# Expert rows transposed by DMA instead of by TensorE and VectorE

**Profile.** One profiled execution on the slowest core, in us unless ns is written; L12 is line 12 of the kernel. 1 busy time (PEld: TensorE's weight loads), 2 busy tenths in 40 slices (PEclk: granted clock), 3 DMA queues, 4 the chain that ended last, 5 costly groups with the idle time before them and its releaser, 6 DMA issues. The chain is left out here.

```text
span 1380.0 us, 46862 instructions
## 1 busy us (share of the span) xinstructions
PE 1255.9 (91%) x19717; PEld 955.6 (69%) x19717; DVE 1040.5 (75%) x4313; ACT 624.2 (45%) x1923; POOL 215.9 (16%) x174
## 2 busy tenths in 40 slices
PE   6799999149999999999999999749999999999996
PEld 3344444028888888988888888635776876867865
DVE  7667999956888888888888888755667567567562
ACT  0256936624555545554555543313444444344442
POOL 0000000000000000000000000042535545455323
PEclk9899999669999999999999999659999999999998
DMA  6000000022000000000000002152526455355213
GB/s 214 7 1 1 0 1 1 0 85 68 23 27 27 23 27 27 27 23 27 27 27 27 23 23 80 51 146 61 113 40 120 87 68 124 42 110 120 33 20 35
DMA packets 59346, 68.42 MB, mean 50 GB/s; under 512 B 10368, under 2 KB 51712, under 8 KB 58880
## 3 DMA queue, kind: packets, MB, share of 16 engines
q0 software_dynamic: 15360, 21.31, 10.3%
q1 hardware_dynamic: 41936, 41.77, 9.5%
q10 hardware_dynamic: 1840, 2.36, 0.5%
HBM read 44.97 MB, written 20.45 MB: 47 GB/s over the span
## 5 line engine op out<-in xcount | busy, mean ns | idle before, releaser
L1318 PE MATMUL ex_ps_f<-all_shared,all_ewh_fc 128*128 128x512 f16 (+1 forms) x768 | 207.3, 347 | 0.5 <-DVE all_shared L1391 0.5
L1263 POOL DMA_INDIRECT ex_got<-state_rows,all_gidx x80 | 86.7, 1084 | 641.1 <-POOLq L1112 617.0
L346 PE MATMUL gu_ps_p<-all_x0h,all_shared 128*128 128x512 f16 x576 | 173.4, 383 | 6.9 <-DVE all_x0l L448 6.9
L1333 PE MATMUL ex_ps_y<-all_ewh_pj,ex_Gl 128*128 128x256 f16 x640 | 174.4, 273 | 0.0
L1333 PE MATMUL ex_ps_y<-all_ewh_pj,ex_Gh 128*128 128x256 f16 x640 | 174.4, 273 | 0.0
L1333 PE MATMUL ex_ps_y<-all_ewl_pj,ex_Gh 128*128 128x256 f16 x640 | 174.4, 273 | 0.0
L1362 ACT ACTIVATE ex_gel<-ex_ps_f,all_fcb 128x512 f32<-128x512 f32 (+1 forms) x192 | 118.1, 616 | 116.3 <-PE ex_ps_f L1318 116.3
L1274 POOL DMA_INDIRECT out_dram<-ex_y,all_sidx x80 | 125.0, 1563 | 222.4 <-ACT ex_y L1375 220.2
L826 PE MATMUL gru_ps_d<-gru_qh,all_shared 128*128 128x128 f16 x672 | 148.4, 221 | 0.0
L1318 PE MATMUL ex_ps_f<-all_shared,all_ewl_fc 128*128 128x512 f16 (+1 forms) x384 | 133.4, 347 | 0.0
L953 ACT ACTIVATE gru_r<-gru_ps_g 128x32 f32<-128x32 f32 x256 | 50.6, 198 | 161.1 <-PE gru_ps_g L812 161.1
(11 more groups left out here) (220 smaller groups left out, 4003.8 us busy)
## 6 DMA issues: line engine op xcount, KB each, us to landing
all_wst_fc<-in_c_fc_dram SPq DMA_DIRECT2D x8, 1024.0 KB, 6.3
all_wst_pj<-in_c_proj_dram SPq DMA_DIRECT2D x8, 1024.0 KB, 10.7
state_rows<-gru_rows SPq DMA_DIRECT2D x33, 128.0 KB, 1.7
lg_xin<-in_xT_dram SPq DMA_DIRECT2D x8, 512.0 KB, 6.7
gru_xin<-in_xT_dram SPq DMA_DIRECT2D x28, 128.0 KB, 2.2
out_dram<-gru_xrows SPq DMA_DIRECT2D x28, 128.0 KB, 1.7
all_shared<-in_iota_dram SPq DMA_DIRECT2D x1, 2048.0 KB, 10.0
out_dram<-all_cst SPq DMA_DIRECT2D x20, 64.0 KB, 1.9
```

Of the source, the lines that this page charges most:

```text
L346: ins = pe.matmul(ps[bank][:], w, x, start=(n == 0), stop=(n == 3 * K - 1))
L1263: pool.indirect_dma_start(out=got[p][:, t], out_offset=None, in_=table, in_offset=bass.IndirectOffsetOnAxis(ap=gidx[:, n:n + 1], axis=0))\
L1318: ins = pe.matmul(ps_f[u % RFC][:, 0:nt * P], w, x, start=(n == 0), stop=(n == 3 * K - 1))
L1333: ins = pe.matmul(ps_y[t % 2][:, 0:D], x[gb][:, k, cs], w[p][1][:, k], start=(n == 0), stop=(n == 3 * HM - 1))
```

**Starting point.**

| | before |
|---|---|
| median of 3 runs | 1382.51 us (1382.18 to 1383.54) |
| profiled execution, its time | 1382.39 us |
| its span | 1380.0 us |
| TensorE matmul busy | 1255.9 us (91%) |
| VectorE busy | 1040.5 us (75%) |
| ScalarE busy | 624.2 us (45%) |
| GpSimd busy | 215.9 us (16%) |

**Task.**

```python
def _L1_ffn_ref(x, gate_w, c_fc, fc_bias, c_proj, proj_bias):
    ...                                              # n = 4096 tokens, D = 256, 8 experts, top 2, cap = 1280
    exp_batches = jnp.einsum('nec,nd->ecd', sec_mask, xt)      # up to 1280 token rows for each expert
    h = jnp.einsum('ecd,edh->ech', exp_batches, c_fc) + fc_bias          # 256 -> 1024
    h = jax.nn.gelu(h, approximate=False)
    exp_out = jnp.einsum('ech,ehd->ecd', h, c_proj) + proj_bias          # 1024 -> 256
    out = jnp.einsum('nec,ecd->nd', cb_weight, exp_out)
```

**Modification.** The transposes on TensorE and the copies on VectorE go, with their PSUM buffers. SyncE issues one DMA transpose per tile, from the gathered rows straight into `xg`, ahead of the weight loads in its list. It waits for the gathers of the group (each group has its own semaphore now, where before there were two, for tiles 0 to 3 and 4 to 9), and for the expert before to have run the group's `fc`. TensorE waits for the DMA transposes of a group in place of the copies. Apart from the removal of the old helpers and their semaphores:

```diff
-        ps_x = [s.ps(f"x{i}", [P, 2 * BLK], F16) for i in range(2)]
...
-        d_g = [[s.sem(f"d_g{p}{g}") for g in range(2)] for p in range(2)]
+        d_g = [[s.sem(f"d_g{p}{g}") for g in range(len(GROUPS))] for p in range(2)]
+        d_xt = [s.sem(f"d_xt{g}") for g in range(len(GROUPS))]
...
             @block.sync
             def _(sp):
-                for n in range(1, E):
+                def transposed(e, g):
+
+                    t0, nt = GROUPS[g]
+                    sp.wait_ge(d_g[e % 2][g], 16 * nt * (e // 2 + 1))
+                    if e > 0:
+                        sp.wait_ge(fc_mm, UNITS * (e - 1) + (g + 1) * HM)
+                    for t in range(t0, t0 + nt):
+                        sp.dma_start(xg[:, :, :, t * P:(t + 1) * P].rearrange("p a k n -> p (a k) n"),
+                                     got[e % 2][:, t, 0:2 * D].bitcast(F16), transpose=True).then_inc(d_xt[g], 16)
+
+                def weights(n):
                     sp.wait_ge(w_lo, 4 * n)
-                    if n == 1:
-                        sp.wait_ge(xt_done, 2 + first)
                     sp.dma_start(wst[0][:], a["c_fc"][n].rearrange("(k p) n -> p k n", p=P)).then_inc(d_w, 16)
                     sp.dma_start(wst[1][:], a["c_proj"][n].rearrange("(k p) n -> p k n", p=P)).then_inc(d_w, 16)
+
+                for e in range(E):
+                    for g in range(len(GROUPS)):
+                        transposed(e, g)
+                    if e + 1 < E:
+                        weights(e + 1)
...
                         def fc(g):
                             t0, nt = GROUPS[g]
-                            pe.wait_ge(xt_done, CT * e + t0 + nt + 2)
+                            pe.wait_ge(d_xt[g], 16 * nt * (e + 1))
...
-                                if g == 0 and m < CT - first:
-                                    T(e, p, first + m, i + 1)
...
-                                if g == 1 and e + 1 < E:
-                                    T(e + 1, 1 - p, t - t0, i + 1 + p)
```

More of the change, by code:

```diff
@@ L1210, in stage_experts @@
         fcb, pjb, wst, wh, wl = (keep[n] for n in ("fcb", "pjb", "wst", "ewh", "ewl"))
-        idh = keep["cst16"][:, H_ID:H_ID + P]
         got = [s.sb(f"got{p}", [P, CT, ROW], U16) for p in range(2)]
@@ L1222, in stage_experts @@
         d_w, d_s = s.sem("d_w"), [s.sem(f"d_s{r}") for r in range(RY)]
-        d_g = [[s.sem(f"d_g{p}{g}") for g in range(2)] for p in range(2)]
-        w_hi, w_lo, xt_mm, xt_done = (s.sem(n) for n in ("w_hi", "w_lo", "xt_mm", "xt_done"))
+        d_g = [[s.sem(f"d_g{p}{g}") for g in range(len(GROUPS))] for p in range(2)]
+        d_xt = [s.sem(f"d_xt{g}") for g in range(len(GROUPS))]
+        w_hi, w_lo = s.sem("w_hi"), s.sem("w_lo")
         fc_mm, gel_done, g_hi, g_lo, y_mm, y1_done, y_done = (
             s.sem(n) for n in ("fc_mm", "gel_done", "g_hi", "g_lo", "y_mm", "y1_done", "y_done"))
-        first = GROUPS[0][1]
+        in_group = [g for g, (t0, nt) in enumerate(GROUPS) for t in range(nt)]
         def uses(n, r):
@@ L1264, in gathers @@
                                                 in_offset=bass.IndirectOffsetOnAxis(ap=gidx[:, n:n + 1], axis=0))\
-                            .then_inc(d_g[p][t >= first], 16)
+                            .then_inc(d_g[p][in_group[t]], 16)
                 def scatters(e, p):
@@ L1287, in _ @@
                 pe.sem_inc(y_mm, CT + 1)
[L1289 to L1301, removed]
                 for i in range(E // 2):
@@ L1366, in proj @@
                             t0, nt = GROUPS[g]
-                            if g == 0:
-                                act.wait_ge(d_g[p][0], 16 * first * (i + 1))
-                                act.wait_ge(d_g[p][1], 16 * (CT - first) * (i + 1))
+                            act.wait_ge(d_g[p][g], 16 * nt * (i + 1))
                             for t in range(t0, t0 + nt):
@@ L1387, in split_low @@
                                              op0=ALU.mult, op1=ALU.subtract).then_inc(w_lo, 1)
[L1389 to L1394, removed]
                 dve.sem_inc(g_lo, RG)
@@ L1399, in _ @@
                                              op0=ALU.mult, op1=ALU.subtract).then_inc(w_lo, 1)
-                for t in range(first):
-                    T(0, t)
                 for i in range(E // 2):
@@ L1416, in fc @@
                                                          in1=Gh[gb][:, m, 0:w], op0=ALU.mult, op1=ALU.subtract).then_inc(g_lo, 1)
-                                if g == 0 and m < CT - first:
-                                    T(e, first + m)
                         def proj(g):
@@ L1427, in proj @@
                                 if g == 1 and e + 1 < E:
-                                    T(e + 1, t - t0)
                                     split_low(e + 1, 1 - p, t - t0)
```

**Effect.** The kernel now needs 1.3% less time.

The kernel after takes 1363.6 us (median of 4 runs, 1362.25 to 1366.37); the kernel before took 1382.87 us in the runs beside it. The ratio is 0.9871, 95% interval 0.986 to 0.9883: 19.3 us or 1.3% faster.

The account below looks back on a forecast made before the run. The prediction took TensorE, busy throughout from 960 us, to bound the experts. From 1382.5 us it took 15.4 for transposes and 2 for the opening, making 1365; it forecast 1366 us, range 1359 to 1410.

Parts of the forecast that it names:

- TensorE's list: Experts 1 to 7: 70 groups of four transposes at 0.22 us leave TensorE's instructions, 15.4 us, all on the path.
- the opening: Expert 0's first product: begins near 927 instead of 924 us after four DMA transposes, without the stop; gains 2 us (0 to 6).
- VectorE: Expert stage: VectorE loses 80 copies but isn't the limit there, so nothing was counted for them.
- DMA throughput: Experts' tile transposes: at 145 ns a packet, 4.6 us a tile, about 70 us an expert, time about 1490; slower 0.29.

**Why the prediction was right.**

The forecast was 1366 us in a range of 1359 to 1410; the kernel takes 1363.6 us, 19.3 us or 1.3% less than before. Its terms, 15.4 us for TensorE's list and 2 us for the opening, make 1365; for the one microsecond more it gave no reason.

**The main cause: TensorE's list.** The prediction said that in the steady part of the expert stage only TensorE's list counts, and that 70 groups of four transposes at 0.22 us come off it, 15.4 us. The trace after shows 15.5 us less from the end of expert 0's second `fc` to the end of the kernel, and an expert of 52.16 instead of 54.4 us. With 76 of the 80 groups put back on TensorE, read by nobody, the expert is back at 54.39 us and the kernel at 1380.7 us, though the DMA transposes and the new order of loads were still in it. This is the cause of four fifths of the win.

**VectorE.** The prediction counted nothing for its 80 copies. With 76 copies of 0.417 us put back, unread, the kernel took 1362.7 us: nothing was the right figure. An engine with 36 us of work in a stretch of 60, behind one that has 60, gave nothing back when it was relieved.

**The opening.** This is the mis-sized term: 2 us forecast, 4.4 us measured. The prediction set two things against each other. In the kernel before, TensorE stopped in the midst of its first product until the rows of tiles 4 to 9 had come; it read that rightly, and the stop was 5.86 us. In exchange, four DMA transposes now stand ahead of the product. For these it took 4 to 8 us, with no row to show for it, and had the product beginning near 927 us. They took 8.1 us from the landing of the rows: three issues of some 1.3 us on SyncE, and 4.08 us from the fourth issue to its landing. So the product begins at 929.85 us, 5.74 us later than before, and the two all but cancel.

The gain came from two parts that the prediction left out. Six more groups of transposes stood in expert 0's own first product, and they cost 1.92 us, as two of them ran at a granted clock of 0.50. And the 96 matmuls of that product up to its second `fc` took 22.21 us instead of 24.53, since fewer of them ran at the low clock. A cost that was too small and two gains that were missing offset each other in part; that the forecast came so near is partly luck. The clock's part is the least certain: in the kernels with the copies put back and with every tile transposed twice the same 96 matmuls took 23.40 and 23.08 us, which would make it 1.1 and 1.5 us instead of 2.3. Why the low clock lasted longer in the kernel before wasn't tested.

The stop itself was largely made by the weight load of 2 MB that SyncE issued at 924 us. With that load alone held back in the kernel before until the gathers had landed, the last gather's wait fell from 6.52 to 3.19 us and the kernel took 1378.5 instead of 1382.4 us. So 3.9 us can be had by one more wait and without a DMA transpose. Against a kernel before with that wait, the change would be worth some 14 us (1378.5 us is 0.9972 of the time before, the kernel after 0.9871).

**DMA throughput.** This was the rival, behind the chance of 0.29 for ending slower and a time near 1490 us: it charged a packet of 256 bytes what a packet of the software queue had cost, 145 ns, or 82 ns as in the hardware queue. The packets behind these prices carry 1.3 and 1.6 KB (5.84 MB in 4391, 4.19 MB in 2624). A packet of a transpose cost 22 ns, so the charge was four to seven times too high: a tile takes 0.76 us of the sixteen engines, not 2.6 to 4.6, and an expert 8 us of them out of the 30 that were free. With every tile transposed twice the kernel took 1364.2 us. A price for each packet must not be carried over from packets five times as large; the prediction used it only for the rival and the range, whose upper end of 1410 us could have been far lower.

The Trainium skill ("Advanced Engine Details and Errata", section X-Bar Transpose (TRN2)) says that transposing DMAs are as fast as regular ones and expects 350 to 400 GB/s for a core. The packet times recorded here don't bear that out: 128 KB in 0.76 us of all sixteen engines is 172 GB/s, while the plain loads of the kernel before, at 82 ns for a packet of 1.6 KB, make 312 GB/s. These are rates of packet times, which overlap in part (the DMA share reaches 1.03 in a stretch shown below), and not a limit that a run here reached, since a new transpose was issued only every 1.31 us. TensorE did a tile in 0.22 us, but the transfer uses engines that were idle.

**What to carry to other kernels.**

Where one engine is busy for every microsecond of a stage, price a change by that engine's instructions alone; the other engines' savings count only once they become the limit. Moving a layout change from that engine to DMA pays when the buffers let it start long before its use, as here from the second expert on; where it stands right before its use, four tiles cost 8 us. And look at what a big load is issued next to: 2 MB of weights issued too early held up the gathers that the first product waited for, and one wait that moved the load behind them gave 3.9 us by itself.

**What was not expected of the hardware.**

**After a pause the low clock lasted for different times.** TensorE starts the first product at a granted clock of 0.50 (1.2 GHz) in every trace, and rises to 1.00 (2.4 GHz) at different times. In the kernel after, which begins it after 18.8 us without work (stretch, busy times of TensorE, its weight loads, VectorE, ScalarE and GpSimd, then the granted clock, the DMA share and GB/s):

```profile
929.80:932.40 2.60, 2.55 (x7) 0.90 (x8) 0.00 (x0) 0.00 (x0) 1.99 (x3) 0.50 0.99 223
932.40:936.00 3.60, 3.60 (x18) 1.68 (x17) 2.47 (x5) 2.06 (x3) 2.69 (x4) 0.98 0.97 207
```

In the kernel with the copies put back on VectorE, after 15.7 us without work:

```profile
930.50:933.50 3.00, 2.92 (x7) 1.02 (x8) 0.00 (x0) 0.14 (x1) 2.12 (x3) 0.50 1.03 217
933.50:937.00 3.50, 3.50 (x13) 1.35 (x12) 2.05 (x4) 1.23 (x2) 2.84 (x3) 0.69 1.01 205
```

The first 96 matmuls took 22.21 us in the kernel after, 23.40 us in this one and 23.08 us in that which transposes twice (after 19.2 us without work), and take 20.72 us at the full clock: the low clock cost 1.5 to 2.7 us for the same matmuls. In the kernel before it was still 0.50 from 932.7 to 938 us, up to 5.3 us after TensorE had resumed. One trace of each kernel was taken, so whether the kernel or the single execution makes the difference isn't shown.

**The stages ahead drift too.** The first gather of the experts starts between 913.23 and 916.15 us in the six traces, though the kernels differ in nothing that it waits for. A microsecond or two between single traces is therefore no result; medians are compared here, or times from a fixed point of the stage.

**A DMA transpose is dear to issue.** One of 128 rows of 512 values holds SyncE's queue for 1.27 us (median), against 0.37 us for the issue of a plain load of 1 MB, and lands 2.5 us after its issue (median). Ten of them keep the queue for 13 us of an expert's 52, which no other work here wants.
